# Row sums of the cross-attention's exponentials in PSUM, and the last bias product ahead of the filler products

## The chip, the cores and the metric

The kernel runs on the 8 cores of one Trainium2 chip, one batch element per core, with no exchange between them. The time is that of the slowest core in device microseconds. Each core has TensorE (PE, and PEld for its weight loads), VectorE (DVE), ScalarE (ACT), GpSimd (POOL) and SyncE (SP), which issues most transfers. All data is fp32.

## The reference

A batch element is 128 tokens of width 160, with a context of 77 tokens of width 256. Two layers follow each other; the change touches the second attention and the last product of the second layer.

```python
# layer 0: cross-attention with 20 heads of width 8, and a residual
x = x + attention(x, context) @ wo0 + bo0
# layer 1: 20 heads of width 64
n = layer_norm(x);  x = x + attention(n, n) @ wo1 + bo1          # a = 1: self
n = layer_norm(x);  x = x + attention(n, context) @ wo2 + bo2    # a = 2: cross, 77 keys
n = layer_norm(x);  h, g = split(n @ w1 + b1)
x = (h * gelu(g)) @ w2 + b2 + x
# attention: softmax(q k^T / sqrt(width)) v, head by head
```

## The kernel before

The program is written out by hand for each engine: what stands first in an engine's block runs first, and semaphores order the engines among each other. The 8 PSUM banks (512 fp32 columns each) are given to named tiles by the table in `psum_places`. A bank has two semaphores: TensorE counts `filled` up, and the engine that reads a tile last counts `drained` up; `free(name)` lets TensorE wait until the tile that was in the bank before is drained.

The second layer's cross-attention (a = 2) goes over its 20 heads in 5 groups of 4. Its scores stand in 6 tiles S(2, 0) to S(2, 5), in banks 0, 3, 6, 1, 2 and 4: four heads of 77 keys in each of the first four, and two in each of the last two, which make up group 4 (`tiles_of`). For each group:

- VectorE takes the maximum of each head's row of scores (`maximum`, L668), negated, into `nmax`.
- ScalarE takes the exponential of each head, 128x77, from PSUM into `probs` (`exps`, L561), with the negated maximum as bias, and has the row added up at the same time. The sum comes out with a second instruction, ACTIVATION_READ_ACCUMULATOR, which writes 128x1 into `total` in SBUF. The last one of a tile counts `drained` of its bank up.
- VectorE inverts the sums (`reciprocals`, L687) from `total` into `recip`, and counts `recip_done` up.
- GpSimd multiplies the group's exponentials with them (`divide`, L843), and counts `norm_done` up.
- TensorE transposes the four heads (`turn`, L298); VectorE (L713) or ScalarE (L576) copies them out, and `heads` (L330) multiplies them with the values. `context_values` (L251 on TensorE, L732 on VectorE) makes these values from the context, and stands between the transposes in TensorE's order.

`residual(2)` puts the residual and a bias into the bank of OUT(2), which is bank 4, and `output` adds the product with `wo2` to it. Then follows the third normalisation: VectorE takes statistics, centres the rows into `z` and scales an identity by the inverse deviation (`scaling`, L748, for which it needs a power from GpSimd). In the meantime TensorE does ten products of zeros (`warm`, L261), which nobody reads. `turn_normalised(2)` (L251, with `scaling` and `z`) transposes the normalised rows, and VectorE (`ntail`, L754) and ScalarE (L598) copy them out.

The last layer: `ten_tails` (L412) and `ten_mains` (L380) make its 10 blocks of 128, in four tiles F; ScalarE does the gelu of the five gate blocks (L650), and VectorE multiplies with the other five (L825, `gated`). TensorE puts the last bias into tile F2, a product of ones with a row of `bias` (L251), and adds the five products with `w2` (L540), each of which loads a gated block as its weights. VectorE adds the residual (L828), and SyncE stores.

`products`, the helper that issues most of TensorE's work, has its matmul on L251, so that many steps carry this line; they are told apart by their tiles. An fp32 product is listed as two passes, each with a weight load.

Of the kernel before, what the change touches and what calls it, by code (L numbers as in the profile page):

```python
# [12 lines left out]
CORES, TOK, DIM = 8, 128, 160  # L13
CTX, CDIM = 77, 256
# [17 lines left out]
SECOND = {"wv0": 2 * DIM, "wo0": DIM, "wo0_tail": DIM, "ident": 128}  # L32
VECTORS = {"g": 6, "b": 6, "b1": 2 * FB}

WARM_UP, WARM_KEYS, WARM_TURNS, WARM_AFTER_A2 = 6, 2, 4, 10


SUBTRACTED = ((0, 1), (0, 3))
# [18 lines left out]
def tiles_of(group):  # L57

    return ((group, 0, 4),) if group < GROUPS - 1 else ((group, 0, 2), (group + 1, 2, 2))
# [19 lines left out]
def psum_places():  # L79

    rows = [
        ((3, 4, 5, 7), [("CK",), ("CQ",), ("CQT",), ("CKT",)]),
        ((0, 1, 2, 6, 7), [("S", 0, g) for g in range(GROUPS)]), ((3,), [("CV",)]),
        ((4, 3, 0, 1, 5), [("T", 0, g) for g in range(GROUPS)]), ((2, 6, 7), [("AV", 0, 0), ("RT",), ("OUT", 0)]),
        ((3,), [("K2", 0)]), ((0, 1), [("LT", 0), ("LTT", 0)]),
        ((2, 4, 5, 6, 7, 1), [("P", n) for n in range(6)]), ((0, 3, 2, 4, 5, 7), [("S", 1, n) for n in range(2 * PAIRS)]),
        ((6, 1, 0, 3), [("V1", n) for n in range(4)]), ((2, 6, 1, 4, 5), [("T", 1, g) for g in range(GROUPS)]),
        ((0, 3, 2), [("AV", 1, n) for n in range(PAIRS)]), ((7,), [("OUT", 1)]),
        ((6, 1), [("K2", 1), ("V2", 2)]), ((0, 3), [("LT", 1), ("LTT", 1)]),
        ((2, 4, 5, 7), [("Q2", n) for n in range(4)]),  # L90
        ((0, 3, 6, 1, 2, 4), [("S", 2, n) for n in range(2 * PAIRS)]), ((5, 7), [("V2", 0), ("V2", 1)]),
        ((0, 3, 6, 1, 2), [("T", 2, g) for g in range(GROUPS)]), ((5, 7, 0), [("AV", 2, n) for n in range(PAIRS)]), ((4,), [("OUT", 2)]),
        ((3, 6), [("LT", 2), ("LTT", 2)]), ((1, 2, 5, 7), [("F", n) for n in range(4)]), ((4,), [("F2",)]),
    ]
    place, used = {}, {}
    for banks, names in rows:
        for at, name in zip(banks, names):
            place[name] = (at, used.get(at, 0))
            used[at] = used.get(at, 0) + 1
    return place  # L100


def two_layers(nc, d, out):
    place = psum_places()
    ctx = ExitStack()
    with ctx:
        def sb(name, shape, dt=F32):
            return ctx.enter_context(nc.sbuf_tensor(name, shape, dt))

        def sem(name):  # L110
            return ctx.enter_context(nc.semaphore(name))
# [15 lines left out]
        x_in, bias, vectors = sb("x_in", [128, DIM]), sb("bias", [128, 4 * DIM]), sb("vectors", [128, sum(VECTORS.values())])  # L127
# [6 lines left out]
        half, zeros, ones = sb("half", [128, 1]), sb("zeros", [128, TOK]), sb("ones", [128, TOK])  # L134
# [22 lines left out]
        nmax, total, recip = (sb(n, [128, 3, GROUPS, 4]) for n in ("nmax", "total", "recip"))  # L157
# [11 lines left out]
            sem(n) for n in ("zeros_ready", "ones_ready", "zeroed_q_tail", "zeroed_bias", "zeroed0", "zeroed_v0", "zeroed_ctx", "zeroed_v2"))  # L169
        own_mask_ready = sem("own_mask_ready")  # L170
        max_done, recip_done, norm_done = sem("max_done"), sem("recip_done"), sem("norm_done")
        exp_done, summed, recip0, spread0, divided0 = (sem(n) for n in ("exp_done", "summed", "recip0", "spread0", "divided0"))
        stats_done, rstd_done, z_done = sem("stats_done"), sem("rstd_done"), sem("z_done")
        gate_done, gated_done, y_done, stored = (sem(n) for n in ("gate_done", "gated_done", "y_done", "stored"))
# [3 lines left out]
        def bank(*name):  # L178
            return banks[place[name][0]]
# [8 lines left out]
        def is_drained(*name):  # L188
            at, before = place[name]
            return drained[at], before + 1  # L190

        def drains(*name):
            return drained[place[name][0]], 1

        def nth(a, g):
            return a * GROUPS + g + 1
# [51 lines left out]
        def _(pe):  # L248
            def products(dst, terms, first=True, last=True):
                for k, (lhsT, rhs) in enumerate(terms):  # L250
                    done = nc.tensor.matmul(dst, lhsT, rhs, start=first and k == 0, stop=last and k == len(terms) - 1)  # L251
                return done

            def free(*name):
                at, before = place[name]
                if before:
                    pe.wait_ge(drained[at], before)

            def warm(n, at):
                for _ in range(n):  # L260
                    nc.tensor.matmul(banks[at][:, 0:TOK], zeros[:, :], zeros[:, :], start=True, stop=True)  # L261
# [263 lines left out]
            output(2, 1)  # L525
            output(2, 2)
            pe.wait_ge(*is_drained("AV", 2, 0))
            warm(WARM_AFTER_A2, place[("AV", 2, 0)][0])
            turn_normalised(2)

# [2 lines left out]
            for n in range(len(TEN_TILES)):  # L533
                ten_mains(WFF, 2, "F", n, FB)
            pe.wait_ge(ld_w2, 16)
            free("F2")
            products(bank("F2")[:, 0:DIM], [(ones[:, :], bias[:, 3 * DIM:4 * DIM])], True, False)
            for c in range(FB):
                pe.wait_ge(gated_done, c + 1)
                done = nc.tensor.matmul(bank("F2")[:, 0:DIM], gated[:, c, :], w2[:, c, :], start=False, stop=(c == FB - 1))  # L540
# [3 lines left out]
        def _(act):  # L544
# [6 lines left out]
            def exps(a, g):  # L551
                keys = KEYS[a]
                if (a, g) in SUBTRACTED:
                    act.wait_ge(*is_drained("S", a, g))
                    nc.scalar.activation(probs[:, g, 0:4 * keys], probs[:, g, 0:4 * keys], ACT.Exp).then_inc(exp_done, 1)
                    return
                act.wait_ge(max_done, nth(a, g))
                for tile, first, n in (tiles_of(g) if a else ((g, 0, 4),)):
                    for j in range(n):
                        c = slice((first + j) * keys, (first + j) * keys + keys)  # L560
                        done = nc.scalar.activation(probs[:, g, c], bank("S", a, tile)[:, j * keys:j * keys + keys], ACT.Exp,  # L561
                                                    bias=nmax[:, a, g, first + j:first + j + 1], accum_out=total[:, a, g, first + j:first + j + 1])
                    done.then_inc(*drains("S", a, tile))

            def context_keys(part):
                act.wait_ge(*is_filled("K2", part))
# [80 lines left out]
            for c in range(FB):  # L647
                n, at = ten_place(c)
# [4 lines left out]
        def _(dve):  # L653
# [24 lines left out]
            def sums(a, g):  # L678
                dve.wait_ge(*exps_done(a, g))
                nc.vector.tensor_reduce(total[:, a, g, :], probs[:, g, 0:4 * CTX].rearrange("p (j n) -> p j n", n=CTX), AX.X, ALU.add).then_inc(summed, 1)  # L680

            def reciprocals(a, g):
                if (a, g) in SUBTRACTED:
                    dve.wait_ge(summed, SUBTRACTED.index((a, g)) + 1)
                else:
                    dve.wait_ge(*exps_done(a, g))
                nc.vector.reciprocal(recip[:, a, g, :], total[:, a, g, :]).then_inc(recip_done, 1)  # L687
# [117 lines left out]
            for g in range(GROUPS):  # L805
                maximum(2, g)
                if (2, g) in SUBTRACTED:
                    subtract_maximum(2, g)
            reciprocals(2, 0)
            reciprocals(2, 1)  # L810
            context_values(0)
            reciprocals(2, 2)
            turned(2, 0)
            reciprocals(2, 3)
            turned(2, 1)
            context_values(1)
            reciprocals(2, 4)
            normalise(2)
            normalised_tail(2)

            for c in range(FB):
                n, at = ten_place(FB + c)
# [7 lines left out]
        @block.gpsimd  # L830
        def _(pool):
            nc.gpsimd.memset(first_q_tail[:, :], 0.0).then_inc(zeroed_q_tail, 1)
            nc.gpsimd.memset(bias[:, :], 0.0).then_inc(zeroed_bias, 1)
            nc.gpsimd.memset(half[:, :], -0.5)
            nc.gpsimd.memset(v0[:, :], 0.0).then_inc(zeroed_v0, 1)
            nc.gpsimd.memset(probs_t[0][:, :, :], 0.0).then_inc(zeroed_ctx, 1)
            nc.gpsimd.memset(v2[:, :], 0.0).then_inc(zeroed_v2, 1)

            def divide(a, g):
                keys = KEYS[a]  # L840
                pool.wait_ge(recip_done, nth(a - 1, g))
                p = probs[:, g, 0:4 * keys].rearrange("p (j n) -> p j n", n=keys)
                nc.gpsimd.tensor_tensor(p, p, recip[:, a, g, :].unsqueeze(2).broadcast_to([128, 4, keys]), ALU.mult).then_inc(norm_done, 1)  # L843

            def rstd_of(k):
                pool.wait_ge(stats_done, 3 * k + 3)
                nc.gpsimd.tensor_tensor(rstd[:, k, :], ve[:, k, :], half[:, :], ALU.pow).then_inc(rstd_done, 1)  # L847

            rstd_of(0)
            for g in range(GROUPS):  # L850
                divide(1, g)
            rstd_of(1)
            for g in range(GROUPS):
                divide(2, g)
            rstd_of(2)
# [49 lines left out]
```

## Time and profile before

| | before |
|---|---|
| median of 2 runs | 78.14 us (78.13 to 78.15) |
| profiled execution, its time | 78.28 us |
| its span, slowest core (core 2) | 76.5 us |
| spans of the other cores | 75.0 to 76.1 us |
| granted clock of TensorE, all cores | 1.000 (the 2.4 GHz level) |
| TensorE busy | 69.5 us, 652 passes |
| ScalarE busy | 34.4 us, 141 instructions |
| VectorE busy | 32.5 us, 92 instructions |
| GpSimd busy | 15.4 us, 23 instructions |

The span goes from the first to the last instruction of a core; the execution's time is longer by what lies around it. An engine's busy time counts instructions that overlap once, and idle time of an engine costs something only where another engine waits for it. The chain of waits goes back from the last instruction to what released each step, and is therefore the first view to read; the timelines then show what would be waited for next. A row of a timeline tells when instructions of one kind start, how long they last together, the engine, line and operation, the tiles written and read, their number, and in brackets the idle time ahead of them and what ended it.

### The profile page before, as it was taken

The page shows a single profiled execution, that of the slowest core. Times are in us where ns is not written, and L with a number is a line of the kernel's source. Part 1 is how long each engine was busy: PE and PEld are TensorE (multiplying, and loading weights), DVE is VectorE, ACT ScalarE, POOL GpSimd, SP SyncE. Part 2 cuts the span into 40 slices and gives each one's busy share as a digit, 9 for nine tenths or more (in the row PEclk, how much of TensorE's full clock was granted, in tenths as well). Part 3 has the DMA queues.
Part 4 walks back from the last instruction along what each step waited for, and adds up shares of the span by engine and source line. Part 5 has one row for each costly group of instructions (what it writes and reads, how often), then busy time and mean ns, then how long its engine had stood idle before and what let it go on. Part 6 is the DMA issues. An engine that isn't in the chain of part 4 may idle for free.

```text
span 76.5 us, 1738 instructions; the slowest of 8 cores (75.0 to 76.5 us)
## 1 busy us (share of the span) xinstructions
PE 69.5 (91%) x652; PEld 59.8 (78%) x652; DVE 32.5 (42%) x92; ACT 34.4 (45%) x141; POOL 15.4 (20%) x23
## 2 busy tenths in 40 slices
PE   4999969997989999997899998999989998999970
PEld 4999559976979998565899996998346997988960
DVE  2002797903720357989310064249557000360350
ACT  0602299620041339899137004026998637402700
POOL 7990000000200001559400020000553300020000
DMA  0969899999999999999500000000000000000001
GB/s 2 249 81 277 280 276 302 301 276 299 272 295 328 286 276 302 304 192 327 168 20 0 0 0 0 0 0 9 0 0 0 0 0 9 0 0 0 0 0 43
DMA packets 6713, 9.89 MB, mean 129 GB/s; under 512 B 721, under 2 KB 5041, under 8 KB 6706
## 3 DMA queue, kind: packets, MB, share of 16 engines
q1 hardware_dynamic: 6512, 9.60, 44.1%
q10 hardware_dynamic: 194, 0.20, 0.7%
q8 instruction: 5, 0.08, 0.4%
q14 instruction: 2, 0.02, 0.1%
HBM read 9.71 MB, written 0.08 MB: 128 GB/s over the span
## 4 chain that ended last, share of the span: by engine, by line
PE 76%; ACT 12%; DVE 6%; issue 2%; POOL 1%; DVEq 0%
PE bank L251 25%; PE bank L380 13%; ACT probs L561 11%; PE bank L261 10%; PE bank L298 7%; PE bank L330 6%; PE bank L286 4%; PE bank L309 3%; PE bank L412 2%; DVE nmax L668 2%; PE bank L392 2%; PE bank L540 2%; DVE ntail L754 2%; PE bank L268 1%; POOL probs L843 1%
## 5 line engine op out<-in xcount | busy, mean ns | idle before, releaser
L561 ACT ACTIVATE probs<-bank,nmax 128x77 f32<-128x77 f32 (+1 forms) x52 | 16.9, 369 | 4.9 <-DVE nmax L668 4.9
L843 POOL TENSOR_TENSOR probs<-probs,recip 128x512 f32<-128x512 f32 (+1 forms) x10 | 8.6, 872 | 22.4 <-DVE recip L687 22.4
L561 ACT ACTIVATION_READ_ACCUMULATOR probs<-bank,nmax 128x1 f32 x52 | 12.2, 234 | 0.0
L380 PE MATMUL bank<-nT,w 128*128 128x128 f32 x80 | 10.0, 280 | 0.0
L380 PEld LDWEIGHTS bank<-nT,w 128*128 128x128 f32 x80 | 9.2, 192 | 0.5
L298 PE MATMUL bank<-second,probs 128*77 128x128 f32 (+1 forms) x60 | 8.6, 276 | 1.0 <-ACT probs L561 0.6
L298 PEld LDWEIGHTS bank<-second,probs 128*77 128x77 f32 (+1 forms) x60 | 6.9, 146 | 3.4 <-issue 3.1
L261 PE MATMUL bank<-zeros 128*128 128x128 f32 x52 | 8.5, 323 | 1.1 <-DVE zeros L654 1.1
L668 DVE TENSOR_REDUCE nmax<-bank 128x4 f32<-128x308 f32 (+3 forms) x17 | 7.7, 495 | 2.7 <-PE bank L286 2.5
L261 PEld LDWEIGHTS bank<-zeros 128*128 128x128 f32 x52 | 7.9, 234 | 1.1 <-DVE zeros L654 1.1
L847 POOL TENSOR_TENSOR rstd<-ve,half 128x1 f32<-128x1 f32 x3 | 1.7, 552 | 29.1 <-DVE ve L741 29.1
L737 DVE BATCH_NORM_STATS2 stats<-bank 128x6 f32<-128x160 f32 x3 | 1.0, 332 | 13.6 <-PE bank L251 13.6
L251 PE MATMUL bank<-wo,oT 128*128 128x160 f32 x40 | 6.1, 304 | 0.3 <-ACT oT L592 0.3
L251 PEld LDWEIGHTS bank<-wo,oT 128*128 128x128 f32 x40 | 5.5, 190 | 0.7 <-ACT oT L592 0.5
L251 PE MATMUL bank<-first_k,wk 128*128 128x96 f32 x40 | 5.1, 275 | 0.7 <-DVE probs_t L713 0.7
L251 PEld LDWEIGHTS bank<-first_k,wk 128*128 128x128 f32 x40 | 4.8, 192 | 0.9 <-DVE probs_t L713 0.9
L286 PE MATMUL bank<-k,qT 64*128 64x128 f32 (+1 forms) x80 | 5.2, 278 | 0.1
L286 PEld LDWEIGHTS bank<-k,qT 64*128 64x128 f32 x80 | 4.8, 187 | 0.5 <-issue 0.2
L251 PE MATMUL bank<-wv,first_k 128*77 128x512 f32 (+1 forms) x12 | 4.9, 527 | 0.0
L568 ACT ACTIVATE k<-bank 128x385 f32<-128x385 f32 x2 | 1.0, 492 | 7.8 <-PE bank L251 7.8
L580 ACT ACTIVATE qT<-bank 128x512 f32<-128x512 f32 (+1 forms) x3 | 1.6, 526 | 5.9 <-PE bank L380 5.9
L576 ACT ACTIVATE probs_t_ctx<-bank 77x512 f32<-77x512 f32 x5 | 3.0, 599 | 2.4 <-PE bank L298 2.4
(99 smaller groups left out, 96.1 us busy)
## 6 DMA issues: line engine op xcount, KB each, us to landing
w<-in_w SPq DMA_DIRECT2D x5, 640.0 KB, 8.8
wo<-in_wo SPq DMA_DIRECT2D x2, 800.0 KB, 14.3
wk<-in_wk SPq DMA_DIRECT2D x2, 640.0 KB, 9.5
wv<-in_wv SPq DMA_DIRECT2D x1, 1280.0 KB, 18.2
w<-in_w SPq DMA_DIRECT2D x1, 400.0 KB, 7.5
second<-in_second SPq DMA_DIRECT2D x1, 384.0 KB, 6.5
first_k<-in_first_k SPq DMA_DIRECT2D x2, 128.0 KB, 3.1
tails_qk<-in_tails SPq DMA_DIRECT2D x4, 64.0 KB, 6.6
```

The lines of the kernel that those rows point to most:

```text
L251: done = nc.tensor.matmul(dst, lhsT, rhs, start=first and k == 0, stop=last and k == len(terms) - 1)
L261: nc.tensor.matmul(banks[at][:, 0:TOK], zeros[:, :], zeros[:, :], start=True, stop=True)
L286: done = nc.tensor.matmul(bank("S", a, 2 * pair + odd)[:, n * keys:n * keys + keys], qT[rows, m, :], k[rows, m, :], start=True, stop=True)
L298: done = nc.tensor.transpose(dst[0:keys, j * TOK:j * TOK + TOK], probs[:, g, j * keys:j * keys + keys], ident)
L309: done = nc.tensor.matmul(dst[r:r + 32, c:c + TOK], v0[:, 20 * HD0 * g + 4 * HD0 * j:20 * HD0 * g + 4 * HD0 * (j + 1)], probs_t[0][:, g, j ...
L330: done = nc.tensor.matmul(dst[r:r + 64, n * TOK:n * TOK + TOK], v[:, h * HD1:h * HD1 + HD1], probs_t[a][:, g, j * TOK:j * TOK + TOK], star ...
L380: return nc.tensor.matmul(dst[:, n * TOK:n * TOK + TOK], w1[:, w, col:col + 128], nT[:, :], start=False, stop=last)
L561: done = nc.scalar.activation(probs[:, g, c], bank("S", a, tile)[:, j * keys:j * keys + keys], ACT.Exp, bias=nmax[:, a, g, first + j:first ...
L576: nc.scalar.activation(probs_t[a][0:keys, g, :], bank("T", a, g)[0:keys, :], ACT.Copy).then_inc(*drains("T", a, g))
L668: done = nc.vector.tensor_reduce(nmax[:, a, g, first:first + n], bank("S", a, tile)[:, 0:n * keys].rearrange("p (j n) -> p j n", n=keys), ...
L843: nc.gpsimd.tensor_tensor(p, p, recip[:, a, g, :].unsqueeze(2).broadcast_to([128, 4, keys]), ALU.mult).then_inc(norm_done, 1)
L847: nc.gpsimd.tensor_tensor(rstd[:, k, :], ve[:, k, :], half[:, :], ALU.pow).then_inc(rstd_done, 1)
```

## The change

Three things are changed.

1. In the cross-attention (a = 2) the sum of a head's exponentials is written to PSUM, into the score tile's own bank, at column 308 and up, behind the four heads' scores (4 x 77 columns); `total` in SBUF is no longer used there. A new semaphore `cross_exps` counts the tiles whose exponentials are done. `cross_reciprocals` inverts straight from PSUM, tile by tile, so that group 4 has two reciprocals of 128x2 instead of one of 128x4, and it is the reciprocal that counts `drained` of the bank up. GpSimd's `divide` waits for that, instead of `recip_done`.
2. The bias product of tile F2 moves from ahead of the last five products to the place right behind the output product of the cross-attention, ahead of the products of zeros. F2 moves from bank 4 to bank 0, which is free there.
3. The products of zeros become 9 instead of 10.

```diff
-WARM_UP, WARM_KEYS, WARM_TURNS, WARM_AFTER_A2 = 6, 2, 4, 10
+WARM_UP, WARM_KEYS, WARM_TURNS, WARM_AFTER_A2 = 6, 2, 4, 9
...
-        ((3, 6), [("LT", 2), ("LTT", 2)]), ((1, 2, 5, 7), [("F", n) for n in range(4)]), ((4,), [("F2",)]),
+        ((3, 6), [("LT", 2), ("LTT", 2)]), ((1, 2, 5, 7), [("F", n) for n in range(4)]), ((0,), [("F2",)]),
...
+        cross_exps = sem("cross_exps")
...
+        def bank_totals(tile, j, n):
+            return bank("S", 2, tile)[:, 4 * CTX + j:4 * CTX + j + n]
...
             pe.wait_ge(*is_drained("AV", 2, 0))
+            free("F2")
+            products(bank("F2")[:, 0:DIM], [(ones[:, :], bias[:, 3 * DIM:4 * DIM])], True, False)
             warm(WARM_AFTER_A2, place[("AV", 2, 0)][0])
             turn_normalised(2)
...
             pe.wait_ge(ld_w2, 16)
-            free("F2")
-            products(bank("F2")[:, 0:DIM], [(ones[:, :], bias[:, 3 * DIM:4 * DIM])], True, False)
             for c in range(FB):
...
                         done = nc.scalar.activation(probs[:, g, c], bank("S", a, tile)[:, j * keys:j * keys + keys], ACT.Exp,
-                                                    bias=nmax[:, a, g, first + j:first + j + 1], accum_out=total[:, a, g, first + j:first + j + 1])
-                    done.then_inc(*drains("S", a, tile))
+                                                    bias=nmax[:, a, g, first + j:first + j + 1],
+                                                    accum_out=bank_totals(tile, j, 1) if a == 2 else total[:, a, g, first + j:first + j + 1])
+                    if a == 2:
+                        done.then_inc(cross_exps, 1)
+                    else:
+                        done.then_inc(*drains("S", a, tile))
...
+            def cross_reciprocals(g):
+                for tile, first, n in tiles_of(g):
+                    dve.wait_ge(cross_exps, tile + 1)
+                    nc.vector.reciprocal(recip[:, 2, g, first:first + n], bank_totals(tile, 0, n)).then_inc(*drains("S", 2, tile))
...
-            reciprocals(2, 0)
-            reciprocals(2, 1)
+            cross_reciprocals(0)
+            cross_reciprocals(1)
...
-                pool.wait_ge(recip_done, nth(a - 1, g))
+                if a == 2:
+                    for tile, _, _ in tiles_of(g):
+                        pool.wait_ge(*is_drained("S", 2, tile))
+                else:
+                    pool.wait_ge(recip_done, nth(a - 1, g))
```

TensorE's order from the last transposes of the cross-attention on, before (`bias,ones` is a bias product, `zeros` the filler, `scaling,z` the transposing product of the normalisation):

```order
L298 MATMUL bank<-second,probs 77x128 x4
L330 MATMUL bank<-probs_t_ctx,v 64x128 x12
L251 MATMUL bank<-wo,oT 128x160 x6
L261 MATMUL bank<-zeros 128x128 x10
L251 MATMUL bank<-scaling,z 128x128 x2
L412 MATMUL bank<-ntail,tails_ff 128x128 x10
L380 MATMUL bank<-nT,w 128x128 x10
L251 MATMUL bank<-bias,ones 128x160
L540 MATMUL bank<-w,qT 128x160 x5
```

And after the change:

```order
L302 MATMUL bank<-second,probs 77x128 x4
L334 MATMUL bank<-probs_t_ctx,v 64x128 x12
L255 MATMUL bank<-wo,oT 128x160 x6
L255 MATMUL bank<-bias,ones 128x160
L265 MATMUL bank<-zeros 128x128 x9
L255 MATMUL bank<-scaling,z 128x128 x2
L416 MATMUL bank<-ntail,tails_ff 128x128 x10
L384 MATMUL bank<-nT,w 128x128 x10
L544 MATMUL bank<-w,qT 128x160 x5
```

The bias product has moved from behind the ten products of the last layer (`nT,w`) to the place ahead of the filler, which is shorter by one.

VectorE's order in the cross-attention, before (`nmax` the maxima, `recip` the reciprocals, `v` the copies of the values, `probs_t_ctx` those of the transposed exponentials):

```order
L668 TENSOR_REDUCE nmax<-bank 128x4 x4
L668 TENSOR_REDUCE nmax<-bank 128x2 x2
L687 RECIPROCAL recip<-total 128x4 x2
L732 COPY v<-bank 77x512
L687 RECIPROCAL recip<-total 128x4
L713 COPY probs_t_ctx<-bank 77x512
L687 RECIPROCAL recip<-total 128x4
L713 COPY probs_t_ctx<-bank 77x512
L732 COPY v<-bank 77x512
L687 RECIPROCAL recip<-total 128x4
L737 BN_STATS stats<-bank 128x6
```

And after the change:

```order
L676 TENSOR_REDUCE nmax<-bank 128x4 x4
L676 TENSOR_REDUCE nmax<-bank 128x2 x2
L693 RECIPROCAL recip<-bank 128x4 x2
L745 COPY v<-bank 77x512
L693 RECIPROCAL recip<-bank 128x4
L726 COPY probs_t_ctx<-bank 77x512
L693 RECIPROCAL recip<-bank 128x4
L726 COPY probs_t_ctx<-bank 77x512
L745 COPY v<-bank 77x512
L693 RECIPROCAL recip<-bank 128x2 x2
L750 BN_STATS stats<-bank 128x6
```

Nothing has moved there; the reciprocals read a bank instead of `total`, and the last one is split in two.

## Rows read from the trace of the kernel before

**Rows 1.** The chain of waits, core 2, in order of time: start, us, what

```profile
52.25 2.57 ACT probs L561 x16
...
55.10 0.71 POOL probs L843
...
66.04 2.23 PE bank L261 x20
...
72.37 0.27 PE bank L251 x2
```

**Rows 2.** The timeline of ScalarE in the cross-attention's exponentials

```profile
52.77 0.20 ACT L561 ACTIVATION_READ_ACCUMULATOR probs<-bank,nmax 128x1 f32 x1
52.87 0.32 ACT L561 ACTIVATE probs<-bank,nmax 128x77 f32<-128x77 f32 x1
...
54.58 0.24 ACT L561 ACTIVATION_READ_ACCUMULATOR probs<-bank,nmax 128x1 f32 x1
...
54.97 0.37 ACT L561 ACTIVATE probs<-bank,nmax 128x77 f32<-128x77 f32 x1
```

**Rows 3.** The timeline of VectorE, GpSimd and TensorE in the same stretch

```profile
51.74 2.21 DVE L668 TENSOR_REDUCE nmax<-bank 128x4 f32<-128x308 f32 x6 [0.60 <-PE bank L286]
...
53.86 0.17 DVE L687 RECIPROCAL recip<-total 128x4 f32<-128x4 f32 x1
...
54.11 0.70 POOL L843 TENSOR_TENSOR probs<-probs,recip 128x308 f32<-128x308 f32 x1 [8.31 <-DVE recip L687]
...
54.85 0.18 DVE L687 RECIPROCAL recip<-total 128x4 f32<-128x4 f32 x1 [0.82 <-ACT probs L561]
...
55.95 0.63 PE L298 MATMUL bank<-second,probs 128*77 128x128 f32 x4 [0.36 <-POOL probs L843]
...
59.02 0.16 DVE L687 RECIPROCAL recip<-total 128x4 f32<-128x4 f32 x1
...
60.19 0.44 PE L251 MATMUL bank<-xb,second 128*128 128x160 f32 x2
```

**Rows 4.** The timeline of ScalarE, exponentials of the first and of the self-attention

```profile
10.23 0.47 ACT L555 ACTIVATE probs<-probs 128x308 f32<-128x308 f32 x1
10.58 0.29 ACT L610 ACTIVATE v<-bank 77x160 f32<-77x160 f32 x1
10.76 0.32 ACT L561 ACTIVATE probs<-bank,nmax 128x77 f32<-128x77 f32 x1
...
32.17 0.36 ACT L561 ACTIVATE probs<-bank,nmax 128x128 f32<-128x128 f32 x1
...
34.92 0.42 ACT L561 ACTIVATE probs<-bank,nmax 128x128 f32<-128x128 f32 x1
```

**Rows 5.** VectorE's groups by form: line, operation, tiles, forms, count | busy us, mean ns

```profile
L742 DVE TENSOR_SCALAR z<-bank,mv 128x128 f32<-128x128 f32 x3 | 1.0, 341 | 0.0
...
L748 DVE TENSOR_SCALAR scaling<-second,rstd 128x128 f32<-128x128 f32 x3 | 0.9, 286 | 0.4 <-POOL rstd L847 0.3
```

**Rows 6.** The timeline around the filler: weight loads (PEld) and the scaled identity

```profile
65.74 2.34 PEld L261 LDWEIGHTS bank<-zeros 128*128 128x128 f32 x20
...
67.48 0.28 DVE L748 TENSOR_SCALAR scaling<-second,rstd 128x128 f32<-128x128 f32 x1
...
68.00 0.53 PEld L251 LDWEIGHTS bank<-scaling,z 128*128 128x128 f32 x4
```

**Rows 7.** The timeline at the last layer, in narrow windows (the rest of a group's passes)

```profile
72.04 0.35 DVE L825 SCALAR_TENSOR_TENSOR qT<-bank,vectors,qT 128x128 f32<-128x128 f32 x1 [3.10 <-ACT qT L650]
72.34 0.30 PE L251 MATMUL bank<-bias,ones 128*128 128x160 f32 x1
72.44 1.39 PEld L540 LDWEIGHTS bank<-w,qT 128*128 128x128 f32 x10
72.48 1.59 PE L540 MATMUL bank<-w,qT 128*128 128x160 f32 x10
72.68 1.39 PE L540 MATMUL bank<-w,qT 128*128 128x160 f32 x9
```

More of the change, by code:

```diff
@@ L808, in _ @@
                     subtract_maximum(2, g)
-            reciprocals(2, 0)
-            reciprocals(2, 1)
+            cross_reciprocals(0)
+            cross_reciprocals(1)
             context_values(0)
-            reciprocals(2, 2)
+            cross_reciprocals(2)
             turned(2, 0)
-            reciprocals(2, 3)
+            cross_reciprocals(3)
             turned(2, 1)
             context_values(1)
-            reciprocals(2, 4)
+            cross_reciprocals(4)
             normalise(2)
```

## The prediction

> **What bounds the kernel now.** I read the spans of the cores first: 75.0 to 76.5 us, all at a granted clock of 1.000, and the chain of waits has the same order of pieces from the second cross-attention on in every one of them, so one core tells the story. Then the chain of waits of the slowest core. Three of its pieces are touched by the change [rows 1]: the exponentials of L561, 2.57 us in one piece, a normalisation on GpSimd of 0.71 us behind them, the 20 passes of the filler product L261, 2.23 us, and the two passes of the last bias product, 0.27 us, right ahead of the last layer. Only then the timelines around these three places, because a piece on a chain is worth only what would not be replaced by the next wait.
>
> At the exponentials, two heads' groups (of four) have to be summed, inverted, divided and transposed before TensorE can go on. TensorE stands idle for 0.36 us ahead of the transposes at 55.95, and GpSimd is named as what ended it [rows 3]. From there on the chain lists TensorE alone up to the copies ahead of the output product, so what is won at 55.95 moves the rest of the kernel with it, and what is lost too.
>
> **Part one: the row sums go to PSUM.** Each of the 20 heads is an ACTIVATE and a READ_ACCUMULATOR, at a pace of 0.300 us (seven of them from 52.87 to 54.97). The read holds ScalarE for 0.10 of that: it starts at 52.77, the next ACTIVATE at 52.87 [rows 2]. What the read costs with PSUM as its destination no row shows, since no ScalarE row before writes PSUM. I bound it by neighbours. An element costs 0.86 ns: the pace is 0.344 at 128 keys (eight from 32.17 to 34.92) and 0.300 at 77, 0.044 over 51 elements. An ACTIVATE that reads SBUF, 308 wide, holds the engine 0.35 us (10.23 to 10.58), which leaves 0.085 beside its elements. One that reads PSUM, 160 wide, holds it 0.18 (10.58 to 10.76), which leaves 0.042 [rows 4]. So an access to SBUF costs ScalarE 0.043 us more than one to PSUM, and a read of the accumulator, with one element and SBUF as its only operand, stands at 0.10, near the SBUF value. If its operand's memory is what sets this, it falls to about 0.057. The other end is that nothing changes: both ACTIVATEs above write SBUF, and differ in their source alone, while the read has no source. Below that, a gain of the whole 0.10 is the most that can be. I take 0.057, because the one operand it has is the one that moves.
>
> The Trainium skill, in Perfetto Trace Analysis, section Optimizing Scalar/DVE Operations, gives an overhead by engine and memory: some 93 ns for ScalarE on SBUF against 51 on PSUM. By the page alone the read would lose 42 ns; the rows above agree for sources, and no run before shows it for a destination. The same sentence speaks against the other half of the change: 60 ns for VectorE on SBUF and 125 on PSUM, so a reciprocal that reads PSUM would lose 65 ns by the page, where the row below has 55.
>
> The second head group ends with the read that starts at 54.58 and takes 0.24, at 54.82 [rows 2]. Seven reads lie ahead of it, so it ends 7 x 0.043 = 0.30 us sooner, at 54.52. Its reciprocal, which starts at 54.85 now, could start at 54.55 [rows 3]. That reciprocal reads PSUM instead of SBUF: the same kind of operation on 128 columns takes 341 ns from PSUM and 286 from SBUF on VectorE [rows 5], so 0.055 more. GpSimd starts 0.25 after a reciprocal's start (54.85 to 55.10, and 53.86 to 54.11), so at 54.55 + 0.25 + 0.055 = 54.86.
>
> A second limit stands at nearly the same place. The first group's reciprocal at 53.86 waits for no sum: VectorE's six maxima run from 51.74 for 2.21 us, to 53.95, and the reciprocal starts right in the end of the last of them [rows 3]. So faster sums don't move it, it grows by 0.055, and GpSimd's first division runs from 54.17 to 54.87. The second can't start before that. Hence 54.87 instead of 55.10, and the transposes at 55.72 instead of 55.95: **0.23 us won**. Even reads that cost nothing would give no more, as GpSimd then is the bound.
>
> What else changes hands here: the bank of a score tile is released by VectorE's reciprocal, not by ScalarE. TensorE's residual product at 60.19 waits for the bank of the last half tile (bank 4). Its reciprocal stands at 59.02 in VectorE's queue behind the copy of the values, and becomes two of half width [rows 3]; two at about 0.2 us end near 59.45, and 0.7 us are left before TensorE asks for it. That copy moves with TensorE, so the distance stays. Cost zero; without this cover it would be what lies beyond 0.7 us. GpSimd's waits change from one semaphore to the bank's own, at no count of instructions; zero too.
>
> **Part two: the last bias product moves ahead of the filler.** Where it was, two passes at 160 columns: 72.34 to 72.48 is one of them, 0.137, so 0.27 the product. The chain puts 0.27 on it, but the layer behind needs its first gated block too. VectorE ends that at 72.04 + 0.35 = 72.39, and the weight load of L540, which loads this block, starts 0.05 later, at 72.44. The matmul itself is listed at 72.48 and the next one at 72.68: 0.20 apart, where passes otherwise follow at 0.137 [rows 7]. That is the start of a matmul that waited for its weights, not of one that followed the bias product. So without the bias product L540's load still starts at 72.44, and the gain is **zero**. The two bounds are 0 and 0.27; I take 0.
>
> Where it goes: the 20 filler passes have weight loads from 65.74 to 68.00, 0.113 each, and the transposing product loads its weights at 68.00 right behind them, while its last input, the scaled identity, is ready at 67.48 + 0.28 = 67.76 [rows 6]. With the 0.05 from a semaphore to a load as above it could have started at 67.81. So the filler overruns the wait by 0.19 and is itself on the path. The change takes away two passes of 0.113 and puts two of 0.137 in: **0.05 us lost**, all of it on the path.
>
> **The sum.** -0.23 + 0.05 + 0 = -0.18 us. The profiled execution took 78.28 us, 1.8 more than its span of 76.5; its own time would become 78.10 and the span 76.3. It lies 0.14 above the median of 78.14, so the median would be 77.96.
>
> **The rivals.** *The destination doesn't matter.* The read still holds 0.10 us, for it is the engine's own turn-around; then only the longer reciprocal (0.055) and the filler (0.05) remain, and the time is 78.24. For it: the two ACTIVATEs that gave me 0.043 differ in their source. Against it: the read has no source and still stands at the SBUF value.
>
> *The bias product does free the tail.* If the wait for the gated block is only an appearance and L540 follows the bias product, 0.27 more is won, 77.69. For it: 72.48 is just one pass behind 72.34, and the chain goes through the bias product. Against it: the load at 72.44, and the gap behind the first pass.
>
> *The read slows ScalarE down.* The next ACTIVATE reads the very bank into which the read writes. If it starts only when that write has ended, a read holds its 0.20 us [rows 2] instead of 0.10; seven of them add 0.70 to the second group's end, and with 0.055 and 0.05 the time is 78.94. It decides from the first: since the exponentials are on the chain, every 0.01 us that a read holds above 0.10 costs 0.07, with nothing to hide it. Against it: ScalarE reads score tiles back to back at the full pace today, and one element per 300 ns is little traffic; but no row shows both at once.
>
> **How the numbers follow.** My forecast 0.48, the destination that doesn't matter 0.28, the freed tail 0.11, the slower read 0.10, anything else 0.03. The predicted time is that of the first, 77.96. The range takes in the first three, 77.69 and 78.24, with the 0.1 by which executions differ (78.13 to 78.28) at the upper end and a little less below: 77.65 to 78.4; it leaves out 0.13. Two per cent, about what a measurement of this kernel can tell from no change, is 1.56 us; a slower read would need 0.22 us more for each of the seven to reach it, and no gain can, since GpSimd stops the first part at 0.23 and the second holds 0.27. So faster by over 2% gets 0.01, within it 0.97, slower 0.02.
>
> **What would show it.** Right: the pace of the cross-attention's heads is near 0.26 instead of 0.300; GpSimd's second division follows the first at once; the idle time of TensorE ahead of the second transposes falls from 0.36 to about 0.1 (the first transposes come 0.055 later, the second 0.23 sooner). The reciprocals take about 0.23 us instead of 0.17. From the filler's first load to the load of the transposing product 2.3 us pass instead of 2.26, and L540's first load still comes 0.05 behind the first gated block, now with TensorE idle ahead of it. Wrong: a pace still at 0.300 (the first rival), a first pass of L540 that comes sooner relative to the last product of L380 (the second), or a read that holds ScalarE above 0.10 (the third). The forecast as a whole would fail if the first group's reciprocal, not the second's, turned out to be what TensorE waits for.

## The result, and the profile after the change

| | before | after |
|---|---|---|
| median of the runs side by side | 78.41 us (42 runs) | 78.27 us (44 runs) |
| profiled execution, its time | 78.28 us | 78.26 us |
| span of its slowest core | 76.5 us (core 2) | 76.5 us (core 7) |
| from the cross-attention's first maximum to the last VectorE instruction's start | 22.37 us | 22.24 to 22.25 us |

The ratio of the times is 0.9974, with a 95% interval of 0.9963 to 0.9986. The medians of the table take in every run, while executions that were disturbed on one or more cores are left out of the ratios, and without them the medians are 78.35 and 78.12. A ratio of 0.9974 is 0.20 us; the stretch that the change touches, the last row, became 0.12 to 0.13 shorter on every core. What comes ahead of it scatters more than that: the first maximum starts between 50.31 and 51.74 by core in the profile before, and between 50.81 and 51.85 after. The two spans are equal because core 7 reached the stretch 0.11 later after the change than core 2 did before. So stretches are compared here, from an event inside the core to the next.

The chain of waits of the changed kernel (core 7), from the score products to the end:

```profile
53.16 1.87 PE bank L255 x4
...
55.07 0.63 PE bank L302 x4
55.71 0.12 issue
55.82 0.63 PE bank L302 x4
...
66.18 2.01 PE bank L265 x18
...
71.96 0.36 DVE qT L838
72.32 0.14 issue
72.46 1.61 PE bank L544 x10
```

Against [rows 1], the exponentials and the division on GpSimd have left the chain of this view: TensorE's own products of the values, at 53.16, lead to the transposes. But the 0.12 us of "issue" ahead of the second transposes is still the wait for GpSimd, which ends at 55.68, as the timeline below and the kernels "one wait each" and "no reads" show. The bias product in front of the last products is gone too, but 0.14 us of "issue" stand there, which were not there before.

The timeline of ScalarE (the same columns as [rows 2]):

```profile
52.85 0.18 ACT L565 ACTIVATION_READ_ACCUMULATOR probs<-bank,nmax 128x1 f32 x1
52.90 0.34 ACT L565 ACTIVATE probs<-bank,nmax 128x77 f32<-128x77 f32 x1
...
54.39 0.29 ACT L565 ACTIVATION_READ_ACCUMULATOR probs<-bank,nmax 128x1 f32 x1
...
54.96 0.49 ACT L565 ACTIVATE probs<-bank,nmax 128x77 f32<-128x77 f32 x1
...
57.49 0.51 ACT L565 ACTIVATION_READ_ACCUMULATOR probs<-bank,nmax 128x1 f32 x1
```

A read holds ScalarE 0.05 us instead of 0.10 (52.85 to 52.90). The pace of the heads is 2.06 / 8 = 0.258 instead of 0.300. But the instructions end later and later behind their starts: the second read takes 0.18, the eighth 0.29, the twentieth 0.51. From the second to the eighth, the ends go from 53.03 to 54.68, 0.275 apart; before [rows 2] they went from 52.97 to 54.82, 0.308 apart. VectorE waits for the ends. Counted at the ends, 0.033 us are won per head, where 0.043 was forecast.

The timeline of VectorE, GpSimd and TensorE around it, to hold against [rows 3]:

```profile
51.85 2.21 DVE L676 TENSOR_REDUCE nmax<-bank 128x4 f32<-128x308 f32 x6 [0.60 <-PE bank L290]
...
53.97 0.17 DVE L693 RECIPROCAL recip<-bank 128x4 f32<-128x4 f32 x1
...
54.23 1.45 POOL L860 TENSOR_TENSOR probs<-probs,recip 128x308 f32<-128x308 f32 x2 [8.32 <-DVE recip L693]
...
54.72 0.18 DVE L693 RECIPROCAL recip<-bank 128x4 f32<-128x4 f32 x1 [0.57 <-ACT probs L565]
...
55.79 0.43 PEld L302 LDWEIGHTS bank<-second,probs 128*77 128x77 f32 x4 [0.32 <-issue]
...
58.89 0.22 DVE L693 RECIPROCAL recip<-bank 128x2 f32<-128x2 f32 x2
...
60.06 0.44 PE L255 MATMUL bank<-xb,second 128*128 128x160 f32 x2
```

Everything here is 0.11 later by the core's own start, as the maxima show. The second reciprocal starts 54.72 - 51.85 = 2.87 us behind the maxima, instead of 3.11, and the second transposes 3.97 (55.82 in the chain), instead of 4.21: 0.24 us sooner. The reciprocals' reads from PSUM cost next to nothing: the two shown take 0.17 and 0.18, as before, and GpSimd starts 0.26 behind the first one, instead of 0.25. The last two, of half width, end at 59.11, and the residual product that needs their bank comes at 60.06; nobody waits.

The filler and the last layer, to hold against [rows 6, 7]:

```profile
65.89 2.11 PEld L265 LDWEIGHTS bank<-zeros 128*128 128x128 f32 x18
...
67.35 0.29 DVE L761 TENSOR_SCALAR scaling<-second,rstd 128x128 f32<-128x128 f32 x1
...
67.92 0.53 PEld L255 LDWEIGHTS bank<-scaling,z 128*128 128x128 f32 x4
...
68.45 0.41 DVE L767 TENSOR_SCALAR ntail<-bank,vectors 128x128 f32<-128x128 f32 x1 [0.58 <-PE bank L255]
...
68.92 0.75 PEld L416 LDWEIGHTS bank<-ntail,tails_ff 32*128 32x128 f32 x20 [0.47 <-DVE ntail L767]
...
71.96 0.35 DVE L838 SCALAR_TENSOR_TENSOR qT<-bank,vectors,qT 128x128 f32<-128x128 f32 x1 [3.10 <-ACT qT L658]
72.43 1.38 PEld L544 LDWEIGHTS bank<-w,qT 128*128 128x128 f32 x10 [0.33 <-issue]
72.46 1.60 PE L544 MATMUL bank<-w,qT 128*128 128x160 f32 x10 [0.17 <-DVE qT L838]
```

The transposing product's load stands 67.92 - 67.64 = 0.28 behind the end of the scaled identity, instead of 0.24; over all cores, measured from the start of the statistics, it is 1.97 instead of 1.92. And the first load of the last products comes 72.43 - 72.31 = 0.12 behind the end of the first gated block, where it was 0.05. TensorE had nothing else to do: 0.33 us of idle time stand ahead of this load.

### The profile page after: what moved, and what is told of

The parts are those of the page before. It is cut to its first block, busy times and chain, and to the rows that moved or that the text cites. A ratio compares the mean times of both kernels' runs of the same rounds, so it can differ in the third digit from the quotient of the medians.

```text
span 76.5 us, 1737 instructions; the slowest of 8 cores (75.4 to 76.5 us)
## 1 busy us (share of the span) xinstructions
PE 69.5 (91%) x650; PEld 59.6 (78%) x650; DVE 32.6 (43%) x93; ACT 33.7 (44%) x141; POOL 15.4 (20%) x23
## 4 chain that ended last, share of the span: by engine, by line
PE 79%; ACT 9%; DVE 6%; issue 2%; ACTq 0%; DVEq 0%
PE bank L255 28%; PE bank L384 11%; PE bank L265 10%; PE bank L302 8%; ACT probs L565 7%; PE bank L290 6%; PE bank L334 6%; PE bank L313 3%; PE bank L416 2%; PE bank L544 2%; PE bank L396 2%; DVE ntail L767 2%; DVE nmax L676 2%; ACT qT L658 1%; PE bank L272 1%
## 5 line engine op out<-in xcount | busy, mean ns | idle before, releaser
L565 ACT ACTIVATE probs<-bank,nmax 128x77 f32<-128x77 f32 (+1 forms) x52 | 16.3, 411 | 4.9 <-DVE nmax L676 4.9
```

## The experiments

My theory was then a sum over three places: the second transposes 0.24 us sooner, the transposing product 0.05 later, the last products 0.06 later. The first rival was that the sums win little and the moved product gains; a second question was why the last products start later. I split the change and touched the waits. Measured stretches, in us (L: start of a weight load; the range over the eight cores is 0.01 or 0.02):

| kernel | maxima to L of second transposes | statistics to L of transposing product | first gated block's start to L of last products | maxima to last VectorE instruction |
|---|---|---|---|---|
| before | 4.18 | 1.92 | 0.40 | 22.37 |
| after | 3.94 | 1.97 | 0.47 | 22.24 |
| sums only | 3.94 | 1.92 | 0.40 | 22.13 |
| bias product only | 4.18 | 1.97 | 0.47 | 22.48 |
| wait for w2 early | 3.94 | 1.97 | 0.40 | 22.18 |
| sums, 9 fillers | 3.94 | 1.80 | 0.40 | 22.01 |
| one wait each | 3.88 | 1.74 | 0.40 | 21.88 |
| no reads | 3.85 | 1.97 | 0.47 | 22.15 |
| one wait each, 4 fillers | 3.88 | 1.74 | 0.40 | 21.88 |

**The sums alone.** Against the changed kernel, the bias product and its bank go back:

```diff
-WARM_UP, WARM_KEYS, WARM_TURNS, WARM_AFTER_A2 = 6, 2, 4, 9
+WARM_UP, WARM_KEYS, WARM_TURNS, WARM_AFTER_A2 = 6, 2, 4, 10
...
-            free("F2")
-            products(bank("F2")[:, 0:DIM], [(ones[:, :], bias[:, 3 * DIM:4 * DIM])], True, False)
             warm(WARM_AFTER_A2, place[("AV", 2, 0)][0])
...
             pe.wait_ge(ld_w2, 16)
+            free("F2")
+            products(bank("F2")[:, 0:DIM], [(ones[:, :], bias[:, 3 * DIM:4 * DIM])], True, False)
```

> Part one alone: the row sums go to PSUM, while the bias product stays ahead of the last five products and the filler has its ten products. My account of the change is that the sums bring 0.24 us at the second transposes (55.82 against 55.95 in the two profiles, less the 0.11 by which the maxima start later after the change), that the filler loses 0.05 and that the tail loses 0.06. By it this kernel is 0.24 us faster than before (ratio 0.997) and 0.1 faster than the whole change; from the transposing product's load to the last VectorE instruction 6.11 us pass, as before, not 6.17. The rival, that the sums bring less and the moved product is what gained, would give a ratio near 1 here.

The ratio is 0.999, 0.9944 to 1.0035, which tells nothing apart. The stretches do: 22.13 against 22.37 before, all of the 0.24 at the second transposes, and the last layer as before. The sums alone are 0.11 better than the whole change in this stretch.

**The bias product alone.** In the kernel before, the product goes ahead of nine fillers (F2 in bank 0, as in the change):

```diff
-WARM_UP, WARM_KEYS, WARM_TURNS, WARM_AFTER_A2 = 6, 2, 4, 10
+WARM_UP, WARM_KEYS, WARM_TURNS, WARM_AFTER_A2 = 6, 2, 4, 9
...
+            free("F2")
+            products(bank("F2")[:, 0:DIM], [(ones[:, :], bias[:, 3 * DIM:4 * DIM])], True, False)
             warm(WARM_AFTER_A2, place[("AV", 2, 0)][0])
...
             pe.wait_ge(ld_w2, 16)
-            free("F2")
-            products(bank("F2")[:, 0:DIM], [(ones[:, :], bias[:, 3 * DIM:4 * DIM])], True, False)
```

> Parts two and three alone: the bias product ahead of nine fillers, the sums in SBUF as before. My account: 0.05 us lost at the filler and 0.06 at the tail, so 0.11 us slower than before (ratio 1.0014); the first load of the last five products starts 0.12 us behind the first gated block, where before it started 0.05 behind. The rival, that the moved product frees the tail, would give up to 0.22 us faster (ratio 0.997).

The ratio is 1.0015 (0.9972 to 1.0058), and the stretch 22.48, 0.11 longer. Its timeline has the same late load as the changed kernel, with the sums in SBUF:

```profile
71.85 0.35 DVE L825 SCALAR_TENSOR_TENSOR qT<-bank,vectors,qT 128x128 f32<-128x128 f32 x1 [3.10 <-ACT qT L650]
...
72.32 1.38 PEld L540 LDWEIGHTS bank<-w,qT 128*128 128x128 f32 x10 [0.33 <-issue]
```

So the move loses at both places, and the rival that it frees the tail falls.

**The wait for w2, earlier.** In the changed kernel:

```diff
             for n in range(len(TEN_TILES)):
                 ten_mains(WFF, 2, "F", n, FB)
-            pe.wait_ge(ld_w2, 16)
+                if n == 1:
+                    pe.wait_ge(ld_w2, 16)
```

> The whole change, with the wait for the load of w2 moved from ahead of the last five products to between the products of the tiles F. The bias product carried this wait before; with the product gone, the first of the five carries two waits, for w2 and for the first gated block. Theory one: a second wait on the instruction costs the 0.07 us by which its load now follows the gated block later (0.12 instead of 0.05). Then the load starts 0.05 behind the block here, and the kernel is 0.06 us faster than the changed one (ratio to before 0.9965). Theory two: an idle TensorE takes 0.07 longer to start than one that has just ended the bias product. Then it stays at 0.12, and the time is that of the changed kernel.

```profile
71.55 0.35 DVE L839 SCALAR_TENSOR_TENSOR qT<-bank,vectors,qT 128x128 f32<-128x128 f32 x1 [3.10 <-ACT qT L659]
...
71.96 1.38 PEld L545 LDWEIGHTS bank<-w,qT 128*128 128x128 f32 x10 [0.27 <-DVE qT L839]
```

The load comes 0.06 behind the block (71.90 to 71.96), with TensorE as idle as before it, and its releaser is VectorE now, where it was "issue". The stretch is 0.06 shorter than after the change, as theory one says; the ratio of 0.9973 (0.9927 to 1.0019) is too wide to show it. It was the wait that the bias product had carried, not the idleness.

The trace of the changed kernel shows how a wait that was met long before can cost this. w2 had landed at 38.96 us. But in this program the load itself waits for w2, the first of its two waits in the code, and the wait for the gated block (L543) has become an instruction of TensorE's own queue, an EVENT_SEMAPHORE (the view of that line; durations in ns, then first and last start in us):

```profile
L543 PEldq EVENT_SEMAPHORE  x1: 51/51/51, 72.4 to 72.4; - x1
```

On every core it starts 0.04 us behind the end of the gated block and takes 0.051, and the load follows 0.025 later: 0.12 in all. In the kernel here the line has no such instruction, the load waits for the gated block itself, and the 0.06 is gone.

**The sums with nine fillers.** As the sums alone, with 9 in place of 10.

> Part one with the bias product at its old place and nine fillers. By the trace of before the ten fillers overrun the scaled identity by 0.19 us (a load could start at 67.81 and starts at 68.00). Nine are 0.23 shorter, so the transposing product should start on the identity, 0.19 sooner, and the kernel be 0.43 us faster than before (ratio 0.9945). If a load behind a wait with further waits on the instruction comes 0.12 behind its releaser instead of 0.05, the gain is 0.12 and the ratio 0.9954. If the filler is not on the path, the time is that of the sums alone (0.997).

```profile
68.42 0.29 DVE L761 TENSOR_SCALAR scaling<-second,rstd 128x128 f32<-128x128 f32 x1
...
68.82 0.52 PEld L255 LDWEIGHTS bank<-scaling,z 128*128 128x128 f32 x4
```

The product's load now follows the identity, but 0.11 behind its end (68.71 to 68.82): it carries three waits, and the late one again stands in an EVENT_SEMAPHORE of 0.051 ahead of it. The gain is 0.12, the middle one of the three forecasts; ratio 0.9949 (0.9892 to 1.0005).

**One wait each.** In the kernel of the sums with nine fillers, waits that follow from others go:

```diff
                 dst, keys = bank("T", a, g), KEYS[a]
-                free("T", a, g)
+                if a != 2:
+                    free("T", a, g)
...
-                free("LT", k)
-                free("LTT", k)
+                if k != 2:
+                    free("LT", k)
+                    free("LTT", k)
```

> The sums in PSUM, the bias product at its old place, nine fillers, and one wait each on two instructions that carry more: the cross-attention's transposes wait for the division alone (that the bank is free follows from it), and the transposing product of the third normalisation waits for the scaled identity alone (its two banks were waited for by TensorE before). If a second wait costs the 0.07 us seen at the last layer, the load of the second transposes comes 0.06 sooner than with two waits (3.88 instead of 3.94 us behind the start of the maxima), and that of the transposing product 1.74 instead of 1.80 behind the start of the statistics; in all 0.48 us faster than before (ratio 0.994). If the 0.07 belongs to the last layer alone, both stay, and the time is that of nine fillers with the sums: 0.36 us, ratio 0.9954.

```profile
54.07 1.45 POOL L862 TENSOR_TENSOR probs<-probs,recip 128x308 f32<-128x308 f32 x2 [8.32 <-DVE recip L695]
...
55.57 0.43 PEld L303 LDWEIGHTS bank<-second,probs 128*77 128x77 f32 x4 [0.32 <-POOL probs L862]
...
67.12 0.29 DVE L763 TENSOR_SCALAR scaling<-second,rstd 128x128 f32<-128x128 f32 x1
...
67.47 0.52 PEld L255 LDWEIGHTS bank<-scaling,z 128*128 128x128 f32 x4
```

GpSimd ends at 55.52 and the load follows at 55.57, 0.05 behind, where the changed kernel had 55.68 and 55.79. The identity ends at 67.41, and the load comes 0.06 behind. No EVENT_SEMAPHORE is left between either pair. The stretch is 21.88, 0.49 shorter than before, where 0.48 was forecast. Its ratio to before is 0.9943 (0.9912 to 0.9973). It beats the kernel before; against the changed one the intervals overlap a little, and the stretch, 21.88 against 22.24, puts it 0.36 us ahead.

**No reads.** In the changed kernel, without the accumulation of the cross-attention's exponentials, and with reciprocals of four score columns.

> The whole change without the 20 reads of the accumulator: the cross-attention's exponentials are not summed, and the reciprocals take four columns of the scores instead (this part of the computation is left out). It measures what the reads still cost. My prediction said that reads at no cost would win nothing more, as GpSimd's second division follows the first at once: then the load of the second transposes stays at 3.94 us behind the start of the maxima, within 0.03. If the sums of the second group are the limit, it comes up to 0.05 x 7 = 0.35 us sooner. The pace of the heads falls to 0.205. If the growing latency of the reads (0.17 to 0.51 us over the 20 heads after the change) comes from them, the ACTIVATEs no longer grow; if it comes from the exponentials' writes to SBUF, they grow faster still.

```profile
51.58 2.21 DVE L676 TENSOR_REDUCE nmax<-bank 128x4 f32<-128x308 f32 x6 [0.60 <-PE bank L290]
...
53.95 1.36 POOL L860 TENSOR_TENSOR probs<-probs,recip 128x308 f32<-128x308 f32 x2 [8.32 <-DVE recip L693]
...
55.43 0.43 PEld L302 LDWEIGHTS bank<-second,probs 128*77 128x77 f32 x4 [0.23 <-issue]
```

Its exponentials by themselves, from the view of one line (durations in ns, first and last start):

```profile
L565 ACT ACTIVATE probs<-bank,nmax x20: 318/389/467, 52.1 to 56.0; 128x77 f32<-128x77 f32 x20
```

Two divisions take 1.36 here, and 1.45 in the changed kernel: there GpSimd waited 0.09 for the second sums. The load comes at 3.85 instead of 3.94. So the sums still were the limit after the change, and GpSimd becomes the limit only 0.09 sooner. The heads start 0.21 apart here, against 0.300 and 0.258, so that a read adds 0.09 with its sum in SBUF and 0.05 with it in PSUM. The ACTIVATEs' own duration grows from 318 to 467 ns with no read in between, but in the changed kernel it reaches 0.65 us at the last head. So a part of the lag is there without reads, and the reads to PSUM add to it; neither of the two forecasts for it fits, and why it grows stays open.

**Four fillers.** As one wait each, with 4 in place of 9.

> As the kernel with one wait each, with four fillers instead of nine, so that TensorE stands idle for about 1.1 us ahead of the transposing product. If the filler's only effect were its length, the time would be that of nine fillers, since the product starts on the scaled identity in both. If idling there lets the granted clock fall to the lower level, the passes behind it take up to twice as long, and the 40 passes of the last layer's first products, 3.4 us, would show it; the row of granted clocks by stretch tells.

The granted clock by stretch (start and end, its length, then busy time by engine, PEclk, DMA):

```profile
66.00:67.50 1.50, 0.65 (x6) 0.46 (x5) 1.29 (x7) 0.00 (x0) 0.55 (x1) 1.00 0.00 0
67.50:68.40 0.90, 0.71 (x4) 0.52 (x4) 0.55 (x2) 0.12 (x1) 0.00 (x0) 1.00 0.00 0
```

The clock stays at its upper level, 1.00, through the idle time ahead of the transposing product (1.08 us without a weight load, 0.89 without a product) and behind it, and the stretch is 21.88. Five fillers less changed nothing here; this was one execution.

## Why the prediction was right and wrong

**The time.** Forecast 77.96, measured 78.27, or 78.12 in the runs that make the ratio. Two terms of the sum failed. The larger one is the base: the sum was set on the median of two runs, 78.14, and the same kernel beside the changed one has 78.41 over 42 runs, or 78.35 in those that make the ratio. So it was 0.21 to 0.27 too low. I drew the range from the change's terms and 0.1 us between executions, and gave the base no width of its own. The other is the tail, put at zero, which cost 0.06. The forecast ratio, 77.96 / 78.14 = 0.9977, stands beside 0.9974 (0.9963 to 0.9986), but the stretch that the change touches gained 0.12 to 0.13 and not 0.18: that the ratio is so near is luck within its interval.

**The read to PSUM: right in kind, too large.** The hold fell from 0.10 to 0.05, where 0.057 was forecast: the memory of its destination sets what this read holds. The rival that the destination doesn't matter falls, and so does the one in which the read slows ScalarE down. But "it ends 7 x 0.043 = 0.30 us sooner" took the pace of the starts for that of the ends. The ends came closer by 0.033 a head, and the second group's sums 0.25 sooner (3.08 to 2.83 behind the maxima).

**The reciprocal from PSUM: mis-sized.** Forecast 0.055 more, measured 0.01 at most: 0.17 to 0.18 us as before, and GpSimd's start 0.26 behind it instead of 0.25. By the Trainium skill (Perfetto Trace Analysis, Optimizing Scalar/DVE Operations), which gives some 60 ns for VectorE on SBUF and 125 on PSUM, an estimate would be 65 ns more; the trace doesn't agree for this instruction. For ScalarE the 93 and 51 ns of the Trainium skill stand beside 0.10 and 0.05 us here, and agree.

**The second limit: misplaced.** "The second can't start before that" put GpSimd at the same place as the sums, and so "even reads that cost nothing would give no more". The kernel without reads is 0.09 sooner. About half of that is the longer reciprocal that I had put ahead of GpSimd's first division; the other half is that the second division starts 0.04 before the first is listed as ended (two of 0.70 in 1.36). The forecast of 0.23 at the second transposes (measured 0.24) was met by luck: the sums' gain was 0.05 too large, the reciprocals' loss 0.045 too large, and the limit too near.

**The filler: right.** 0.05 forecast, 0.05 measured, with the sums and without. The sign that I named for it was worded wrongly: the 2.3 us hold from the moved bias product's first load (65.61 to 67.92), while from the filler's own they are 2.03, as the bias product now stands ahead of it.

**The tail: wrong.** "So without the bias product L540's load still starts at 72.44, and the gain is zero." That the product was hidden is right, and no gain came. But the line `pe.wait_ge(ld_w2, 16)` stayed where it was, and its wait passed from the bias product to the first of the last products, which already waited for its gated block. That pushed the late wait into an EVENT_SEMAPHORE of 0.051 and cost 0.06 us, which the kernel with the early wait gives back. The order with its waits could have shown it beforehand, and the trace of before had its price. The transposes that wait for GpSimd and for a bank start 0.14 behind GpSimd's end at 55.81 [rows 1, 3], and their load 0.11 behind it:

```profile
55.92 0.43 PEld L298 LDWEIGHTS bank<-second,probs 128*77 128x77 f32 x4 [0.57 <-issue]
```

The load that waits for one gated block alone comes 0.05 behind it [rows 7], and I didn't ask why they differ.

**The sum.** Forecast -0.23 + 0.05 + 0 = -0.18; measured in the stretch -0.24 + 0.05 + 0.06 = -0.13. The time's own 0.20 has an interval of 0.11 to 0.29, which holds both, so that only the stretches tell them apart.

## What to carry to other kernels

Before an instruction is moved away, look which waits it carries: a wait that it took in the shade of other work falls to the next instruction, and where that one is waited for, it costs, here 0.06 us. Row sums that another engine waits for can go to spare columns of the bank that ScalarE reads, which halves the hold of each read; the gain is to be counted at the ends of the instructions. For steps of a tenth of a microsecond compare stretches inside a core, and give the base of a sum the width of its own runs.

## What was not expected of the hardware

- The end of ScalarE's instructions falls behind their start in an unbroken row. Without reads the starts are 0.21 apart and the duration grows from 0.318 to 0.467 over 20; with reads to PSUM the read's duration grows from 0.18 (the second) to 0.51 (the last), and with reads to SBUF from 0.20 to 0.24 by the eighth.
- On TensorE, a load with one wait came 0.05 to 0.06 us behind its releaser's end in all the cases above, and one with two or three waits 0.11 to 0.12. The traces show the difference: in these the first wait in the code is on the load itself, and the late one, last in the code, is in an EVENT_SEMAPHORE of 0.051 us ahead of it. The tails' first load (L416) carries six waits with the late one first in the code, so that the load itself waits for it and the other five were passed before; it comes 0.06 behind its releaser (68.86 to 68.92 in the changed kernel). So by these traces not the number of waits costs, but where the late one stands. A kernel with two waits in turned order was not run.
- Four products of zeros kept the granted clock at 1.00 as well as nine or ten.
